# A decoder layer on eight cores: mask awaited later, residual rows added later, output lows on VectorE, cross stage reordered

### What does this kernel compute?

```python
def attn(x, wq, wkv, wo):              # x (4, 256, 512), 32 heads of 128
    scores = einsum('bqhd,bkhd->bhqk', q[..., :128], k) * 192 ** -0.5
    probs = softmax(where(causal, scores, -1e30))
    return einsum('bhqk,bkhd->bqhd', probs, v).reshape(B, S, 4096) @ wo

def xattn(text, features, Wq, bq, Wk, bk):     # features (4, 1601, 512)
    Q, K = text @ Wq.T + bq, features @ Wk.T + bk
    return softmax(Q @ K.T * 512 ** -0.5) @ features

def ffn(x, ...):                       # 512 -> 256 -> 512, QMAX = 127
    gate = quant(x * inv_gate) @ w_gate.T * s_gate
    up = quant(x * inv_up) @ w_up.T * s_up
    inter = clip(silu(gate) * up, -10, 10)
    return quant(inter * inv_inter) @ w_down.T * s_down

x = layernorm(x + attn(x, wq, wkv, wo))
x = layernorm(x + xattn(x, ctx, Wq, bq, Wk, bk))
x = layernorm(x + ffn(x, ...))
```

### What does the change do?

The wait for the mask moves to the masking of pair 0, and mask and residual rows are loaded later. TensorE projects Q of pair 1 ahead of the scores of pair 0. The identity product of the residual rows moves from turn 2 to the output of pair 14, and the first output product starts the bank. The low parts of the output weights move from GpSimd to VectorE. In the cross stage the key bias column is computed after the first chunk of scores, the scaling of feed-forward weights comes behind the low parts of the query, and the third weight is handled later. In the feed-forward part the transposes of the up branch come earlier and the scaling of x2 later. The counts of idle products, which keep TensorE going, change.

```diff
 def low_engine(k):
-    return None if whole(k) else "pool" if k[0] in ("o", "cols") else "dve"
+    return None if whole(k) else "pool" if k[0] == "cols" else "dve"
...
-                if n == INDEX[("v", 1)]:
+                if n == INDEX[("q", 2)]:
                     sp.dma_start(mask[:, :], mask_in).then_inc(mask_here, 16)
-                if n == INDEX[("o", 0)]:
+                if n == INDEX[("o", PAIRS // 2)]:
                     sp.dma_start(x_own[:, :], x_rows).then_inc(own_in, 16)
-                if n == INDEX[("o", PAIRS // 2)]:
                     sp.dma_start(rows[:, :], ffn_rows).then_inc(ffn_rows_in, 16)
...
                 mine = [k for k in BY_TURN[p + 1] if high_engine(k) == "act"]
+                if p == 1:
+                    q_copy(p)
                 if p > 0:
                     exp_scores(p - 1)
+                if p > 1:
                     q_copy(p)
...
             xp_high(0)
-            high(("ffn", 2))
...
             xp_high(2)
+            high(("ffn", 2))
             xp_high(3)
...
             def mask_scores(p):
+                if p == 0:
+                    dve.wait_ge(mask_here, 16)
...
-            dve.wait_ge(mask_here, 16)
             for p in range(PAIRS):
                 mine = [k for k in BY_TURN[p + 1] if low_engine(k) == "dve"]
                 if p > 1:
                     mask_scores(p - 1)
+                    low(("o", p - 1))
                 if p > 0:
                     normalise(p - 1)
...
                 low(mine[2])
+                if p == 1:
+                    low(mine[3])
...
             normalise(PAIRS - 1)
+            low(("o", PAIRS - 1))
...
                 low(("rows", j))
-            dve.wait_ge(ffn_rows_in, 16)
-            scale_ffn(0)
-            scale_ffn(1)
             for c in range(DC):
                 dve.wait_ge(qp_hi, c + 1)
...
             ch.step(nc.vector.tensor_scalar(cb, cb_bank[:, 0:1], XSCALE, None, ALU.mult))
-            scale_ffn(2)
+            dve.wait_ge(ffn_rows_in, 16)
+            scale_ffn(0)
+            scale_ffn(1)
...
             xp_low(1)
+            scale_ffn(2)
...
+            xp_low(2)
             low(("ffn", 2))
-            xp_low(2)
             xp_low(3)
...
-            ch.step(scaled(x2[:, :], x2[:, :]))
...
             quantise(in_xs, 2).then_inc(qi_done, 1)
+            ch.step(scaled(x2[:, :], x2[:, :]))
+            ch.settle()
...
                       lambda b, c: w_parts[b][:, slot, c * S:(c + 1) * S], range(DC)).then_inc(v_mm, 1)
+                q_project(1)
                 scores(0)
...
             for p in range(1, PAIRS):
-                q_project(p)
-                if p == 2:
-
-                    pe.wait_ge(own_in, 16)
-                    nc.tensor.matmul(o_bank[:, :], ident[:, :], x_own[:, :], start=True, stop=False)
                 if p > 1:
+                    q_project(p)
                     output(p - 2)
...
             output_head(PAIRS - 2, 0)
+            pe.wait_ge(own_in, 16)
+            nc.tensor.matmul(o_bank[:, :], ident[:, :], x_own[:, :], start=False, stop=False)
             transpose_p(PAIRS - 1)
...
-            keep_clock(8)
+            keep_clock(10)
...
-
-            exact(cb_bank[:, 0:1], lambda k: qt[:, k, :], lambda k: bk[:, k:k + 1], range(DC)).then_inc(cb_mm, 1)
...
             context_scores(0)
+            exact(cb_bank[:, 0:1], lambda k: qt[:, k, :], lambda k: bk[:, k:k + 1], range(DC)).then_inc(cb_mm, 1)
             context_scores(1)
...
-            keep_clock(23)
+            keep_clock(22)
...
                 transpose_quantised(0, j, quant_gate, gate_t_bank, gate_t_mm)
+            transpose_quantised(1, 0, quant_up, up_t_bank, up_t_mm)
             project_quantised(0, 0, gate_out)
-            transpose_quantised(1, 0, quant_up, up_t_bank, up_t_mm)
+            transpose_quantised(1, 1, quant_up, up_t_bank, up_t_mm)
             project_quantised(0, 1, gate_out)
-            transpose_quantised(1, 1, quant_up, up_t_bank, up_t_mm)
...
             ins.then_inc(qi_mm, 1)
+            keep_clock(2, gate_t_bank[1])
             pe.wait_ge(qi_out, 1)
```

More of the change, by code:

```diff
@@ L824, in exact, with keep_clock @@
                 return ins
-            def keep_clock(n):
+            def keep_clock(n, to=idle_bank):
                 for _ in range(n):
-                    nc.tensor.matmul(idle_bank[:, :], zeros[:, 0:P], zeros[:, :], start=True, stop=True)
+                    nc.tensor.matmul(to[:, :], zeros[:, 0:P], zeros[:, :], start=True, stop=True)
             w_parts = (w_hi, w_lo)
@@ L930, in attend, with output_head @@
                 ins.then_inc(pv_mm, 1)
-            def output_head(p, h, stop=False):
+            def output_head(p, h):
                 slot = w_slot(("o", p))
@@ L937, in output_head @@
                 return three(o_bank[:, :], lambda a, _: at[:, a, h * P:(h + 1) * P],
-                             lambda b, _: w_parts[b][:, slot, h * D:(h + 1) * D], [0], start=False, stop=stop)
+                             lambda b, _: w_parts[b][:, slot, h * D:(h + 1) * D], [0], start=p == 0 and h == 0, stop=False)
             def output(p):
```

### Where does the old version spend its time?

The page is one execution under the profiler, slowest core; times in us unless marked ns, Lnnn a source line. Parts: engine busy times, 40 slices in busy tenths (PEclk is TensorE's granted clock), DMA queues, the critical chain, the costliest instruction groups (busy, mean ns, idle before and its releaser), DMA issues.

```text
span 236.6 us, 4278 instructions; the slowest of 8 cores (233.4 to 236.6 us)
## 1 busy us (share of the span) xinstructions
PE 225.2 (95%) x1651; PEld 205.0 (87%) x1654; DVE 150.8 (64%) x318; ACT 142.9 (60%) x268; POOL 56.6 (24%) x31
## 2 busy tenths in 40 slices
PE   7699999999999999999999999999999899999970
PEld 2479989999999999999999999999998499988540
DVE  0228795758595866858483756748484567767754
ACT  3138977758585776758585766768585723642310
POOL 0000443052708163452504123140404000000300
PEclk9799999999999999999999999999999999999998
DMA  4998999677778769996887557374737052000001
GB/s 90 353 310 265 319 331 332 215 266 190 303 191 284 220 239 274 283 323 233 287 255 256 175 190 253 105 263 117 276 106 262 1 175 94 1 0 3 0 1 44
DMA packets 13844, 46.62 MB, mean 197 GB/s; under 512 B 1792, under 2 KB 2432, under 8 KB 13696
## 3 DMA queue, kind: packets, MB, share of 16 engines
q1 hardware_dynamic: 13824, 46.35, 59.8%
HBM read 46.08 MB, written 0.26 MB: 196 GB/s over the span
## 4 chain that ended last, share of the span: by engine, by line
PE 87%; issue 5%; DMA 3%; DVE 2%; POOL 1%; POOLq 0%; SPq 0%; DVEq 0%
PE bank L815 67%; PE bank L823 8%; PE bank L1010 3%; PE bank L915 3%; DMA raw<-w_stream 3%; PE bank L871 2%; PE bank L854 1%; PE bank L829 1%; PE bank L952 1%; POOL raw L395 1%; PE bank L1042 1%; DVE small L651 0%; POOL small L386 0%; DVE raw L647 0%; PE bank L1000 0%
## 5 line engine op out<-in xcount | busy, mean ns | idle before, releaser
L815 PE MATMUL bank<-w_hi,xt 128*128 128x256 f32 (+1 forms) x408 | 80.5, 287 | 0.0
L564 DVE TENSOR_TENSOR w_lo<-raw,w_hi 128x1024 fp32r<-128x1024 f32 (+1 forms) x53 | 63.3, 1222 | 16.2 <-ACT w_hi L404 14.6
L404 ACT CAST w_hi<-raw 128x1024 fp32r<-128x1024 f32 (+1 forms) x69 | 70.7, 1051 | 2.7 <-DMA raw<-w_stream 2.7
L377 POOL TENSOR_TENSOR w_lo<-raw,w_hi 128x1024 fp32r<-128x1024 f32 x16 | 38.3, 2393 | 126.9 <-ACT w_hi L404 126.9
L815 PEld LDWEIGHTS bank<-w_hi,xt 128*128 128x128 f32 x408 | 65.2, 189 | 0.5
L815 PE MATMUL bank<-w_lo,xt 128*128 128x256 f32 (+1 forms) x204 | 57.7, 283 | 0.0
L815 PE MATMUL bank<-xt,w_hi 128*128 128x256 f32 x240 | 44.7, 284 | 0.0
L815 PEld LDWEIGHTS bank<-xt,w_hi 128*128 128x128 f32 x240 | 37.5, 188 | 1.3
L815 PEld LDWEIGHTS bank<-w_lo,xt 128*128 128x128 f32 x204 | 38.5, 189 | 0.2
L815 PE MATMUL bank<-xt,w_lo 128*128 128x256 f32 x120 | 33.6, 280 | 0.0
L591 DVE TENSOR_TENSOR at<-bank,at 128x256 fp32r<-128x256 f32 x15 | 6.4, 424 | 35.9 <-ACT at L431 35.9
(11 more groups left out here) (124 smaller groups left out, 282.7 us busy)
## 6 DMA issues: line engine op xcount, KB each, us to landing
raw<-w_stream SPq DMA_DIRECT2D x70, 512.0 KB, 5.2
raw<-ctx_cols SPq DMA_DIRECT2D x6, 512.0 KB, 5.7
raw<-ctx_rows SPq DMA_DIRECT2D x6, 512.0 KB, 4.4
rows<-ffn_rows SPq DMA_DIRECT2D x1, 1152.0 KB, 9.2
x_f<-x_cols SPq DMA_DIRECT2D x2, 256.0 KB, 5.8
raw<-w_stream SPq DMA_DIRECT2D x2, 256.0 KB, 6.9
x_own<-x_rows SPq DMA_DIRECT2D x1, 256.0 KB, 13.4
raw<-ctx_rows SPq DMA_DIRECT2D x1, 256.0 KB, 2.5
```

The lines of the kernel that those rows point to most:

```text
L377: pool.tensor_tensor(lo, raw_of(k), hi.bitcast(F32), ALU.subtract).then_inc(lo_done["pool"], 1)
L404: nc.scalar.copy(parts(k)[0], raw_of(k)).then_inc(hi_done["act"], 1)
L564: nc.vector.tensor_tensor(lo, raw_of(k), hi.bitcast(F32), ALU.subtract).then_inc(lo_done["dve"], 1)
L815: ins = nc.tensor.matmul(out_, lhs(a, st), rhs(b, st), start=start and k == 0, stop=stop and k == n - 1)
```

### How fast was the old version?

| What | Value |
| --- | --- |
| timed, median of two | 239.65 us |
| profiled execution, its own time | 238.35 us |
| its span, slowest core (6) | 236.6 us |
| spans of the eight cores | 233.4 to 236.6 us |
| TensorE busy | 225.2 us (95%) |
| VectorE busy | 150.8 us (64%) |
| ScalarE busy | 142.9 us (60%) |
| GpSimd busy | 56.6 us (24%) |
| granted TensorE clock, mean | 0.988 of full |
| idle time of TensorE's weight loads before the first gate projection | 0.37 us |
| the same before the transposes of pair 15's probabilities (L915), two times | 0.22 and 0.19 us |

### What did the forecast say?

TensorE was taken to bound the kernel; core 6 summed -0.2 -0.4 -0.3 +0.7, near -0.2 us, cores like 3 about -1.0 -0.4 -0.3. It took -0.7 us: 238.95 us, range 237.7 to 240.2.

### What happened to the run time?

The edit saved 0.99% of the run time.

The changed kernel took 237.66 us (median of 18 runs), the kernel before, run beside it, 239.14 us (median of 17). Their ratio is 0.9901, with a 95% interval of 0.9869 to 0.9932: faster by 1.0%, which is 2.4 us of 239.14. That is over three times the 0.7 us that was forecast, and the median lies 0.04 us under the stated range. The ratio leaves out executions in which one die was over 1% slower than the other at a lower clock, or that took over 1.5% longer than the fastest of their kernel; what is left I call the compared runs. The medians keep all executions and lie only 1.5 us apart. Of the 1.3 us between 237.66 and the forecast of 238.95, 0.5 is no merit of the change: the kernel before took 239.14 us here, where the forecast set out from 239.65.

The account below looks back on a forecast made before the run.

Parts of the forecast that it names:

- That TensorE bounds the pairs and VectorE has room there: Head pairs: TensorE busy 225.2 of 236.6 us; VectorE, 64% busy, takes 1.2 us more per pair without a stall.
- The feared delay of 0.1 us per pair: Output low ahead of normalising makes VectorE late for each pair's scores, 0.1 us in each of 14, giving 240.4 us.
- The mask's wait: Pair 0's scores: TensorE's wait for the operand's low part removed, 1.0 us on core 3, 0.2 us given to core 6.
- The residual product in pair 14, 0.4 us gained: Product costs 0.86 us in pair 2, only half before pair 15's transposes (0.62 us; weight loads idle 0.22 and 0.19).
- The cross stage, 0.7 us more on a core that does not wait: Two scalings (2.40 us) and maxima (0.56) now delay the first exponential; TensorE's transposes wait about 0.7 us more.
- the forecast's ends, 203.4 and 202.5: Cross stage: chunk maxima on VectorE end near 203.4 instead of 202.5; 0.2 us taken off for earlier scores.
- The feed-forward part, 0.3 us: Tail: up transposes fill TensorE's idle time before the first gate projection, worth 0.3 us.
- -0.2 us for core 6: Slowest core, sum of mask, residual, feed-forward and cross terms: -0.2 -0.4 -0.3 +0.7, near -0.2 us.
- cores like 3: Cores with both the mask and cross-query waits gain more: about -1.0 -0.4 -0.3 us.
- the two cross effects cancelling: Cores like 3: removed 0.8 us wait for the projected cross query offsets the added 0.7 us wait for the exponential.

Follow-up runs that it names:

- the first four experiments: Start, cross stage, feed-forward part, and residual rows with output lows, each alone in the kernel before: ratios 0.9957, 0.9970, 0.9959, 0.9991.

### Why was the prediction right or wrong?

The kernel became faster by 1.0% (ratio 0.9901, 0.9869 to 0.9932). The main cause is that TensorE no longer stands behind two loads which VectorE awaited in the wrong place, the mask's before the first head pair and the feed-forward weights' before the cross scores; a shorter feed-forward part is added to that. Alone, the changes at these two loads gave 1.0 and 0.7 us and the feed-forward part 1.0, with 2.4 us for all. Four parts were put into the kernel before one at a time. The start (mask loaded and awaited later, Q of pair 1 ahead of the scores of pair 0) gave 0.9957 (1.0 us); the cross stage (key bias and scaling of the feed-forward weights behind the first scores) 0.9970 (0.7 us); the feed-forward part (up transposes ahead of the gate products) 0.9959 (1.0 us); and the later residual rows with the output lows on VectorE 0.9991 (nothing that can be told from zero). The product of the four is 0.9878, which agrees with the whole within its interval. A second sum goes over all cores of the compared runs (those that the ratios use). The mean core took 235.0 us before and 233.5 with the whole change, 1.5 us less; the four parts took 0.6, 0.0, 0.8 and 0.4 us from it, which is 1.8.

- **That TensorE bounds the pairs and VectorE has room there: right.** From pair 1's scores to the end of pair 15 the kernel took 156.11 us before and 156.03 after, with 1.2 us more of VectorE's work per pair. The feared delay of 0.1 us per pair is not in the trace.
- **The mask's wait: right in kind, too small in size.** The prediction gave its removal 0.2 us on core 6 and 1.0 on core 3. Over the four traced kernels in which VectorE awaits the mask early and the scores follow directly, 18 of 32 cores made TensorE wait for pair 0's operand, 0.2 to 1.9 us; over the three traced kernels with the later wait, none of 24. The stretch from the first split product to pair 1's scores fell from 11.22 us to 10.84 on the mean core. With the mask's wait moved and nothing else it took 10.76 us; with Q of pair 1 ahead and nothing else the wait stayed, for another operand, up to 1.3 us. So it was the place of the wait, not the order of the products.
- **The residual product in pair 14, 0.4 us gained: too large, and reached by a wrong reading.** With that move and the output lows alone the pairs took 155.97 us instead of 156.11. The transposes fell from 0.62 to 0.44 us in the chain, 0.18 us. The rest of the 0.4 came from adding two idle times of the weight loads, 0.22 and 0.19 us; a weight load may be idle while the products that it feeds are still running. The first of them was no loss: on all eight cores the first transpose product began 0.23 us after the product before it, as such products follow each other without a wait. From it to the product behind the transposes it was 0.54 us before and 0.36 after.
- **The cross stage, 0.7 us more on a core that does not wait: right in kind, too large.** Core 6 took 14.72 us from the cross projections to the first transposes before, and the new order takes 15.08 on every core: 0.36 us. The new wait for the exponential is the one that was foreseen, but it is 0.5 us where the forecast's ends, 203.4 and 202.5, made it 0.9. It had taken the idle time of 0.21 us of the weight load as a wait already there; the products of no core waited there before.
- **The feed-forward part, 0.3 us: too small.** From the first gate product to the idle products behind the up projection it took 2.22 us instead of 2.76, and 0.1 us came back in the last stretch. The forecast counted only the idle time before the first gate product, 0.37 us of the weight loads; the up branch's second half had waited for its operand as well, 0.16 us of the weight loads.
- **The step that failed: from single cores to the time.** The prediction summed -0.2 us for core 6 and about -1.7 for cores like 3, with the two cross effects cancelling, and took -0.7 as a mix; measured were 2.4 us. Cores do not keep their waits from run to run: which core the loads reach late changes, and the time is that of the unluckiest. In the six traced kernels with the old cross order 27 of 48 cores waited for the projected query, up to 1.3 us, and in the old start up to 1.9 us. A part that wins nothing on the mean core (cross stage: 15.08 us against 14.96 in the trace, 235.0 us with either order in the compared runs) still cut the kernel's time by 0.3%. It takes away the tail of this spread, which reached 17.48 us in the traced kernels with the old order.
- **What was left out: the clock.** After the waits of 1.3 us for the query on two cores the granted clock went to about 0.7 in the windows of some 6 us, and the three score chunks took 7.99 us instead of 6.44; after a wait of 1.7 us at the start it went to 0.62. Each of these three waits cost a little over twice its length. The Trainium skill, in "TensorE: Matmul & The Clock Gate", "What's actually happening", says that a hardware block sets the gate "based on how busy the PE has been recently". The three falls, each begun about 1 us after the end of such a wait, agree. Not every such wait did it: of eight waits of 1.2 to 1.9 us for these operands in the eight traces three were followed by a lower clock, and the longest of all (1.9 us) was not, so the length of a wait does not decide it by itself.

How much of the gain goes with the clock can be estimated by sorting the compared runs. A core with a mean clock under 0.989 (in the kernel before such cores took 236.9 us on average, the others 234.5) was seen in 29 of 32 runs of the kernel before (those beside the first four experiments), in 7 of 12 with the start alone, in 6 of 11 with the cross stage alone, in 8 of 10 and 9 of 10 with the other two parts, and in 6 of 14 with all. Runs with such a core took 238.96 us on average before and 237.70 after; runs without one 237.47 (three runs) and 235.86. So 1.3 to 1.6 us of the gain are there with the clock alike, and some 0.8 of the 2.2 us between the averages of all (238.82 and 236.65) come from the rarer loss. For the cross stage alone the two kinds of run took 238.87 and 237.36 us, hardly less than before, so there nearly all of the gain is that the loss became rarer. This sorts a few runs, those of the kernel before are not the ones timed beside the changed kernel, and a core can lose clock at its first loads as well as behind one of the two waits; no run changed the clock alone.

Still open is why the feed-forward part measured 1.0 us (interval 0.2 to 1.7), and 0.8 on the mean core of its runs, where its trace shows 0.45. Open too is what shortened the mean core by 0.4 us with the residual rows and output lows, where the pairs show 0.14. A late first load with its own loss of clock (granted 0.67 and 0.76 on core 6 before) is not touched by the change, and such cores were seen with the mask's wait alone as well.

### What carries over to other kernels?

Put a wait for a load at its first use and not ahead of unrelated work on the same engine: here VectorE's work behind such a wait came late, and with it TensorE, by up to 1.9 us. On several cores read the waits of all of them, in more than one trace if there is one, and take the longest rather than that of the core that happened to be slowest; a seam whose length varies is worth more than its mean. Count a wait of TensorE of over a microsecond at up to about twice its length (three of eight such waits cost that here), and read idle time from its products, not from its weight loads.

### What did the runs show of the hardware?

The low part of a 128x1024 piece took 2.39 us on GpSimd and 1.22 us on VectorE, and one on VectorE took 1.72 us where it overlapped a GpSimd one by 0.63 us (core 6 of the kernel before). The normalising of probabilities on VectorE (128x256) shows the same on more rows. In the kernel before, 56 of 256 overlapped work of GpSimd and took 0.75 us or more, the other 200 0.35 us each; after the change none overlapped and all 256 took 0.35 to 0.36 us.

```profile
62.90 2.40 POOL L377 TENSOR_TENSOR cols_lo<-raw,cols_hi 128x1024 fp32r<-128x1024 f32 x1
...
64.68 0.76 DVE L581 TENSOR_SCALAR prob<-prob,small 128x256 f32<-128x256 f32 x1
...
65.55 0.35 DVE L581 TENSOR_SCALAR prob<-prob,small 128x256 f32<-128x256 f32 x1
```

These are rows of two timelines of that core 6. TensorE did not wait for the longer ones, as the unchanged length of the pairs shows (156.11 and 156.03 us). The loss of clock behind a wait of 1.3 us was larger than the wait (1.55 us), though TensorE was busy again at once; the clock was back at 1.00 in the window that begins 6 us after the wait. Loading the mask (128 KB) later did not bring the first product forward (7.05 us on the mean core, against 6.82, one trace of each).
